# A causal power attention block: the weight survey moved from projection into attention, and more steps' denominators summed by DMA

### What does this kernel compute?

```python
q, k, v = jnp.split(h @ w_qkv, 3, axis=-1)             # 16 heads of 32
q, k = layernorm(apply_rope(q)), layernorm(apply_rope(k))
a = jnp.tril(jnp.einsum('bhnd,bhmd->bhnm', q, k) ** 4)
x = x + ga * (jnp.einsum('bhnm,bhmd->bhnd', a / a.sum(-1, keepdims=True), v) @ w_out)
h = layernorm(x) * (1 + cb) + sb
h = silu(h @ w_gate) * (h @ w_up)                      # 512 -> 2048
x = x + gb * (two_largest_of_four(h) @ w_down)
```

### What was edited?

The survey leaves projection, whose peeled steps become fewer (6 and 4 around the loop in place of 8 and 10). It now runs in attention in head groups 0 to 2, one weight a group: four loads of 1 MB into `feed` a group, each read by four reductions of 128x512 on VectorE, two steps apart. The all-reduce over partitions and the scales move to the last group. In chunks 3 to 6 `by_dma` takes steps with i % 3 == 1 in place of i % 4 == 2. The product with the inverse denominators comes four steps later. Gating of w_out and the slicing in the last chunk are spaced two steps apart.

```diff
-        weight_piece = [sb(f"weight_piece{i}", [P, 3, E]) for i in range(2)]
-        piece_max = sb("piece_max", [P, 16 * 3])
...
-        FIRST, PEELED, TAIL, LAST = -2, 8, NB - 10, NB + 2
+        FIRST, PEELED, TAIL, LAST = -2, 6, NB - 4, NB + 2
...
-                if surveys(s):
-                    t = s - SURVEY
-                    wait(dve, piece_loaded[par], (t - par) * (3 * 8) + 3 * 16)
-                    dve.tensor_reduce(piece_max[:, bass.ts(t, 3)], weight_piece[par][:, :, :], axis=AX.X, op=ALU.max,
-                                      apply_absolute_value=True).then_inc(surveyed, 1)
...
-        by_dma = [st for st in range(S) if st not in diagonals and steps[st][0] >= 2 and steps[st][1] % 4 == 2]
+        by_dma = [st for st in range(S) if st not in diagonals and
+                  (steps[st][1] % 3 == 1 if 3 <= steps[st][0] < NCH - 1 else steps[st][0] >= 2 and steps[st][1] % 4 == 2)]
...
-        NORMAL_AT = [chunk_end[j] + WEIGH_LAG + 7 for j in range(NCH)]
+        NORMAL_AT = [chunk_end[j] + WEIGH_LAG + 11 for j in range(NCH)]
+        SURVEY_AT = (52, 72, 92, 112)
+        SURVEYS = 3 * len(SURVEY_AT) * KT
...
-        HIGH_AT = [LAST_START + 9, LAST_START + 17]
+        HIGH_AT = [LAST_START + 10, LAST_START + 19]
         REST_AT = [LAST_START + 13, LAST_START + 21]
-        GATE_AT, SCALES_AT = 12, 60
+        GATE_AT, SCALES_AT = 40, 60
...
+            def load_weights(g, q):
+                wait(sp, surveyed, (g * len(SURVEY_AT) + q) * KT)
+                sp.sem_inc(load_open, 1)
+                sp.dma_start(weights[:, :, :], quarters[g][q]).then_inc(weights_loaded, 16)
...
-            starts += [(REST_AT[0] + 1.6, load_half, 2), (REST_AT[0] + 3.6, load_half, 3)]
-            starts += [(LAST_START + BPC * 3 + 3 + WEIGH_LAG + 1.5, load_rows, 0), (REST_AT[1] + 3.6, load_first_att, 0)]
+            starts += [(REST_AT[0] + 2.6, load_half, 2), (REST_AT[0] + 6.6, load_half, 3)]
+            starts += [(LAST_START + BPC * 3 + 3 + WEIGH_LAG + 1.5, load_rows, 0), (REST_AT[1] + 6.6, load_first_att, 0)]
+            surveys = [(at - 9.5, load_weights, q, 0) for q, at in enumerate(SURVEY_AT)]
...
-            pool.partition_all_reduce(sizes[:, :], keep["own_max"][:, :], channels=P, reduce_op=RMAX).then_inc(sizes_ready, 1)
...
+                if g == NG - 1:
+                    pool.wait_ge(own_ready, OWN)
+                    pool.partition_all_reduce(sizes[:, :], own_max[:, :], channels=P, reduce_op=RMAX).then_inc(sizes_ready, 1)
...
+            def survey(g, q, p):
+
+                dve.wait_ge(weights_loaded, (g * len(SURVEY_AT) + (q + 1)) * 16)
+                dve.tensor_reduce(piece_max[:, g, bass.ts(q * KT + p, 1)], weights[:, p, :], axis=AX.X, op=ALU.max,
+                                  apply_absolute_value=True).then_inc(surveyed, 1)
...
+                    for q, at in enumerate(SURVEY_AT):
+                        if g < 3 and (st - at) % 2 == 0 and 0 <= (st - at) // 2 < KT:
+                            survey(g, q, (st - at) // 2)
+                    if g == 2 and st == S - 1:
+                        own_sizes()
+                    if g == NG - 1 and st == SCALES_AT:
                         scales()
                     for w in range(2):
-                        if g == NG - 1 and 0 <= st - REST_AT[w] < KT:
-                            slice_rest(w, st - REST_AT[w])
+                        if g == NG - 1 and (st - REST_AT[w]) % 2 == 0 and 0 <= st - REST_AT[w] < 2 * KT:
+                            slice_rest(w, (st - REST_AT[w]) // 2)
```

More of the change, by code:

```diff
@@ L288, in projection_phase @@
         rest_stored = [sem(f"rest_stored{i}") for i in range(2)]
-        piece_loaded = [sem(f"piece_loaded{i}") for i in range(2)]
-        surveyed = sem("surveyed")
         w_out_loaded = sem("w_out_loaded")
@@ L298, in projection_phase @@
         qk_dst = qk_scr.rearrange("a (c p) n -> a p c n", p=P)
-        weight_rows = [ins[w].rearrange("(p k) n -> p (k n)", p=P) for w in ("w_gate", "w_up", "w_down")]
-        FIRST, PEELED, TAIL, LAST = -2, 8, NB - 10, NB + 2
[L306 to L311, removed]
+        FIRST, PEELED, TAIL, LAST = -2, 6, NB - 4, NB + 2
         def live(t):
@@ L359, in step @@
                         sp.dma_start(x_in[dst][:, :], x_v[t]).then_inc(x_loaded[dst], 16)
-                if surveys(s):
-                    t = s - SURVEY
-                    wait(sp, surveyed, t - 1)
-                    for n in range(3):
-                        sp.dma_start(weight_piece[par][:, n, :], weight_rows[n][:, bass.ts(t, E)]).then_inc(piece_loaded[par], 16)
                 if live(s):
@@ L479, in step @@
                     dve.tensor_scalar(x_shift[:, :], x_mv[:, 0:1], x_rstd[:, :], -1.0, ALU.mult, ALU.mult).then_inc(xshift_done, 1)
-                if surveys(s):
-                    t = s - SURVEY
-                    wait(dve, piece_loaded[par], (t - par) * (3 * 8) + 3 * 16)
-                    dve.tensor_reduce(piece_max[:, bass.ts(t, 3)], weight_piece[par][:, :, :], axis=AX.X, op=ALU.max,
-                                      apply_absolute_value=True).then_inc(surveyed, 1)
-            steps(dve, step)
[L487 to L491, removed]
+            steps(dve, step)
         @block.scalar
@@ L627, in attention_phase @@
         kept_scale = sb("kept_scale", [P, 1])
+        weights = keep["feed"][:, :].rearrange("p (k e) -> p k e", k=KT)
+        piece_max = sb("piece_max", [P, 3, NCH // 2 * KT])
+        own_max = keep["own_max"]
         raw_half = [keep["feed"][:, n * 2 * CHUNK:(n + 1) * 2 * CHUNK].rearrange("p (k n) -> p k n", k=HALF_ROWS) for n in range(2)]
@@ L679, in attention_phase @@
         first_att_loaded = sem("first_att_loaded")
+        weights_loaded = sem("weights_loaded")
+        surveyed = sem("surveyed")
+        own_ready = sem("own_ready")
         steps = [(j, i) for j in range(NCH) for i in range(BPC * (j + 1))]
@@ L779, in attention_phase @@
         PACKED_AT = [chunk_end[j] + WEIGH_LAG + 3 for j in range(NCH)]
-        NORMAL_AT = [chunk_end[j] + WEIGH_LAG + 7 for j in range(NCH)]
+        NORMAL_AT = [chunk_end[j] + WEIGH_LAG + 11 for j in range(NCH)]
+        SURVEY_AT = (52, 72, 92, 112)
+        SURVEYS = 3 * len(SURVEY_AT) * KT
+        OWN = 6
+        quarters = [ins[w].rearrange("(q p k) n -> q p (k n)", p=P, q=4).rearrange("q p (k e) -> q p k e", k=KT)
+                    for w in ("w_gate", "w_up", "w_down")]
         w_out = keep["w_out"][:, :].rearrange("p (k e) -> p k e", k=KT)
@@ L836, in store @@
                 sp.dma_start(att_dst[g, :, j * CHUNK:(j + 1) * CHUNK], att[j % 2][:, :]).then_inc(att_stored[j % 2], 16)
+            def load_weights(g, q):
+                wait(sp, surveyed, (g * len(SURVEY_AT) + q) * KT)
+                sp.sem_inc(load_open, 1)
+                sp.dma_start(weights[:, :, :], quarters[g][q]).then_inc(weights_loaded, 16)
             def load_half(g, n):
                 w, h = n // 2, n % 2
+                sp.wait_ge(surveyed, SURVEYS)
                 wait(sp, first_rest, n - 1)
@@ L874, in group @@
                 own = inside + (first if is_first(g) else later)
+                if g < 3:
+                    own += surveys
                 if g == NG - 1:
@@ L1045, in group @@
                     for w in range(2):
-                        if g == NG - 1 and u % HALVES == 1 and 0 <= st - HIGH_AT[w] < KT:
-                            slice_high(w, st - HIGH_AT[w])
+                        if g == NG - 1 and u % HALVES == 1 and (st - HIGH_AT[w]) % 2 == 0 and 0 <= st - HIGH_AT[w] < 2 * KT:
+                            slice_high(w, (st - HIGH_AT[w]) // 2)
             def slice_high(w, k):
@@ L1193, in turned_rest, with own_sizes @@
                     dve.tensor_tensor(turned_parts[:, 1, k, :], squares[:, k, :], turned_parts[:, 0, k, :], ALU.subtract)
+            def survey(g, q, p):
+                dve.wait_ge(weights_loaded, (g * len(SURVEY_AT) + (q + 1)) * 16)
+                dve.tensor_reduce(piece_max[:, g, bass.ts(q * KT + p, 1)], weights[:, p, :], axis=AX.X, op=ALU.max,
+                                  apply_absolute_value=True).then_inc(surveyed, 1)
+            def own_sizes():
+                dve.wait_ge(surveyed, SURVEYS)
+                dve.tensor_reduce(own_max[:, 0:3], piece_max[:, :, :], axis=AX.X, op=ALU.max).then_inc(own_ready, 3)
+                for n, src in ((3, cols[:, 3, :]), (4, cols[:, 2, :]), (5, keep["gate_b"][:, :])):
+                    dve.tensor_reduce(own_max[:, n:n + 1], src, axis=AX.X, op=ALU.max, apply_absolute_value=True).then_inc(own_ready, 1)
             def raise_step(g, st):
@@ L1228, in group @@
                             invert(g - 1, j)
-                    if is_first(g) and 0 <= st - GATE_AT < KT:
-                        gate_out(st - GATE_AT)
-                    if is_first(g) and st == SCALES_AT:
+                    if is_first(g) and (st - GATE_AT) % 2 == 0 and 0 <= st - GATE_AT < 2 * KT:
```

(7 more changed lines are left out.)

### What did one profiled run look like?

How to read it: one execution, slowest core, us unless ns; L and a number is a source line. 1 busy time by engine, 2 the same in 40 slices (tenths; PEclk the granted TensorE clock), 3 DMA queues, 4 the chain that set the end, 5 groups by cost and what they waited for, 6 DMA issues and landing times. The chain is left out here.

```text
span 2924.5 us, 58891 instructions
## 1 busy us (share of the span) xinstructions
PE 2788.7 (95%) x24336; PEld 1292.1 (44%) x24336; DVE 2086.9 (71%) x2166; ACT 1723.2 (59%) x2212; POOL 382.8 (13%) x267
## 2 busy tenths in 40 slices
PE   6999969999999999999999988899999999999997
PEld 3877823333333333333333323344444444444443
DVE  3788758988888888888898876764545455555553
ACT  3766668888889888988889874422222222222221
POOL 2888820000000000000000000000000000000000
PEclk8999979999999999999999998999999999999999
DMA  4465455557554584557655452210101010101000
GB/s 156 138 181 165 109 126 136 133 128 159 136 123 106 126 172 121 119 122 154 145 122 126 106 127 100 77 44 1 44 1 44 0 44 0 44 1 43 1 15 15
DMA packets 199945, 271.34 MB, mean 93 GB/s; under 512 B 94352, under 2 KB 143504, under 8 KB 185872
## 3 DMA queue, kind: packets, MB, share of 16 engines
q0 software_dynamic: 18432, 123.74, 18.8%
q1 hardware_dynamic: 181264, 143.99, 17.9%
HBM read 111.97 MB, written 42.20 MB: 53 GB/s over the span
## 5 line engine op out<-in xcount | busy, mean ns | idle before, releaser
L1035 ACT ACTIVATE squares<-pair_ps 128x1024 f32<-128x1024 f32 (+3 forms) x1152 | 1049.6, 961 | 126.1 <-PE pair_ps L912 118.3
L1206 DVE TENSOR_TENSOR powers<-squares 128x2048 f32<-128x2048 f32 x404 | 906.8, 2285 | 125.9 <-ACT squares L1035 124.1
L932 PE MATMUL pair_ps<-powers,shared 128*32 128x512 f32 (+3 forms) x4608 | 558.9, 560 | 16.1 <-ACT squares L1035 14.8
L950 PE MATMUL pair_ps<-powers,ones 128*32 128x512 f32 (+3 forms) x3744 | 445.1, 550 | 0.0
L1536 ACT ACTIVATE shared<-ring,unscale 128x512 f32<-128x512 f32 x128 | 87.9, 687 | 525.8 <-PE ring L1443 525.8
L912 PE MATMUL pair_ps<-q_stack,shared 128*32 128x512 f16 (+3 forms) x5120 | 362.0, 367 | 16.9 <-ACT squares L1035 14.1
L1457 PE MATMUL y_ps<-w_down,kept 128*128 128x512 f16 x1536 | 339.8, 381 | 10.6 <-DVE kept L1653 10.6
L1613 DVE SCALAR_TENSOR_TENSOR hid<-ring,unscale,shared 128x512 f32<-128x512 f32 x128 | 95.9, 749 | 299.1 <-ACT shared L1536 299.1
L912 PEld LDWEIGHTS pair_ps<-q_stack,shared 128*32 128x32 f16 x5120 | 138.7, 97 | 354.0 <-issue 272.4
L912 PE MATMUL pair_ps<-first_q,shared 128*32 128x512 f16 (+3 forms) x4096 | 283.0, 361 | 9.4 <-DVE ones L1101 7.6
L1457 PEld LDWEIGHTS y_ps<-w_down,kept 128*128 128x128 f16 x1536 | 151.0, 98 | 195.2 <-DVE kept L1653 11.1
(11 more groups left out here) (176 smaller groups left out, 3356.8 us busy)
## 6 DMA issues: line engine op xcount, KB each, us to landing
power_sum<-powers POOLq DMA_DIRECT2D x108, 1024.0 KB, 7.9
shared<-qk_scr SPq DMA_DIRECT2D x128, 128.0 KB, 5.0
x_in<-in_x SPq DMA_DIRECT2D x32, 256.0 KB, 3.0
v_scr<-v_out SPq DMA_DIRECT2D x32, 256.0 KB, 3.6
qk_scr<-qk_round SPq DMA_DIRECT2D x32, 256.0 KB, 2.5
qk_scr<-qk_rest SPq DMA_DIRECT2D x32, 256.0 KB, 2.4
first_q<-qk_scr SPq DMA_DIRECT2D x64, 128.0 KB, 3.2
shared<-v_scr SPq DMA_DIRECT2D x32, 256.0 KB, 6.6
```

Source lines behind the costliest of these rows:

```text
L932: mm = pe.matmul(sums_ps(j)[hh * D:(hh + 1) * D, 0, n0:], v_grp[:, i, hh * D:(hh + 1) * D], both(powers, st, POWBUF)[:, hh, n0:], start=(i ...
L950: mm = pe.matmul(sums_ps(j)[hh * D:(hh + 1) * D, 1, n0:], ones[:, :], both(powers, st, POWBUF)[:, hh, n0:], start=(i == 0), stop=(st == ch ...
L1035: act.activation(half(squares, u, SQBUF)[:, :, n0:], score_ps(u)[:, :, n0:], ACT.Square).then_inc(squares_ready, 1)
L1206: dve.tensor_tensor(pw[:, :, :], sq[:, :, :], sq[:, :, :], ALU.mult).then_inc(dve_powers, 1)
```

### What were the times without the change?

| | |
|---|---|
| median of 3 runs | 2928.69 us (2923.19 to 2933.91) |
| profiled execution: time, span | 2926.34 us, 2924.5 us |
| granted TensorE clock, mean | 0.981 |
| busy: TensorE, VectorE, ScalarE, GpSimd | 95%, 71%, 59%, 13% |
| survey: reductions on VectorE, mean of one | 16 of 128x1536, 1.753 us |
| last chunk: ScalarE (L1055) waits for a weight half | 6.9 us, once |

### Faster or slower?

Slower: a run takes 1.7% more time than it did.

The changed kernel takes 2977.41 us (median of 5 runs, 2975.64 to 2979.24) against 2928.69 us for the kernel before: 1.7% slower, a ratio of 1.0172 with the 95% interval 1.0156 to 1.0189. The profiled execution has a span of 2973.8 us and a mean granted TensorE clock of 0.973.

What follows compares the result with a forecast made beforehand. The prediction took TensorE to set the pace in attention. From 2928.7 us it took off 20 for denominator products and 4 for slicing, and added 9 for VectorE stalls: 2914 us, range 2893 to 2938 us.

Steps and rivals of the forecast that it cites:

- TensorE sets the pace, and six fewer sets of denominator products a group free 20 us: Attention: TensorE's matmuls hardly wait; 24 fewer sets of denominator products over four groups, 0.85 us each, save 20 us.
- The chain falls behind by about a microsecond per addition; VectorE stands 9 us in all: Attention, chunks 5 and 6: DMA additions lag about a microsecond each; VectorE stalled on tiles not yet freed costs 9 us.
- Rival in the prediction: Attention: additions take 9.6 us, chunks 3 to 6 wait, some 10 us a group, about 2950 us; chance of slower 0.18.
- The survey frees nothing in projection: Projection: qk products run at 11.70 us per 20 us with or without the survey, so removing it gains nothing.
- The survey mostly fits into VectorE's idle time in attention: Attention: 48 added reductions of about 0.6 us, 10 us a group, mostly fit VectorE's 33 us of idle time.
- The wider spacing in the last chunk gives 4 us: Last chunk: wider spacing of the slicing removes most of ScalarE's 6.9 us wait for a weight half, 4 us less.

### Why was the prediction wrong?

The prediction was 2914 us, faster; 2977 us was measured, 1.7% slower. **Main cause: the additions of powers by DMA are a serial chain.** Each is issued only after the one before has landed, one follows another every 9.3 us in the long chunks, and three steps of attention take 6.8 us. The rule of every third step put alone into the kernel before made it 1.9% slower (2980.76 against 2925.59 us). With that rule taken out of the changed kernel it was 0.5% faster than before (2913.6 us). With that rule in the kernel before, and the additions dealt to two independent chains in three of four head groups, the kernel took 2934.37 us; chunk 6 took 63.3 us there and 69.9 us in the group left with one.

Step by step:

- *TensorE sets the pace, and six fewer sets of denominator products a group free 20 us.* The price was about right and the conclusion not. The products' busy time fell by 22.7 us, and with two chains chunk 6 was 0.9 us shorter than before: two sets less at about 0.9 us each, one set more for the second sum. In the changed kernel the stalls at the chunk's end took more than that back.
- *The chain falls behind by about a microsecond per addition; VectorE stands 9 us in all.* This is the step that failed. The mechanism was named, its size was not: chunks 5 and 6 got 60.6 us longer. The lag was taken from 7.9 us, the median landing, against a third step every 7.1 us, and that median mixes two kinds of transfer. The trace of the kernel before keeps them apart by line, the first copy of a chunk (L1086) and the additions (L1090):

```profile
L1086 POOL DMA_DIRECT2D power_sum<-powers x24: 553/557/859, 436.5 to 1665.6; - x24
DMA to landing us min/median/max: 4.5/4.9/8.0
```

```profile
L1090 POOL DMA_DIRECT2D power_sum<-powers x84: 835/845/912, 447.4 to 1740.2; - x84
DMA to landing us min/median/max: 6.9/8.3/13.0
```

  An addition lands in 8.3 us in the median, and what counts is the distance of two issues that wait for one another, 9.0 to 9.8 us in chunk 5 of the kernel before. After the change it was 9.3 us. Against the 6.8 us of three steps there, that is 2.5 us per addition, not 1. The six additions of chunk 5 lie five such intervals apart, so the last is some 12 us late. VectorE needs a power tile again after eight steps, 18 us; less the 8.3 us of the addition itself, that leaves some 10 us of lag for nothing. By this estimate a lag of 1 us per addition would have cost nothing in a chunk, and 2.5 us overruns the slack by 2 or 3 us at its end. The trace has more: VectorE stands for 4.87 us, and then TensorE for 7.06 us before the sum. Why the estimate falls short was not worked out. The chain was already at its limit before the change (four steps are 9.1 us), and the 75.7 us that GpSimd waited for landings in one group were a sign of it. A wait of an idle engine costs nothing, but it shows that the chain has no slack left.
- *Rival in the prediction: additions take 9.6 us, chunks 3 to 6 wait for the chain, about 2950 us.* That was the right story; it was held to be the less likely one, and its price was too low: 10 us a group, where chunks 5 and 6 alone cost 15 us. (Its sum is not clear either: 10 us a group left after the gain would be 2969 us; 2950 us takes the gain off once more.) A lag of a chain adds up over the chunk. The granted clock took its part too: after 7 us of near idleness TensorE's granted clock was 0.56 and 0.76 in two windows of 5 us, which mix its levels of 1.2 and 2.4 GHz, and eight products took 1.94 in place of 1.03 us. How much of the 49 us is clock was not separated. The page "TensorE: Matmul & The Clock Gate" of the Trainium skill says, in its part on the clock gate, that an idle array falls back to half its clock, 1.2 GHz, and that activity brings 2.4 GHz back; the 0.56 and 0.76 in windows of 5 us, and 1.00 right after, agree with it.
- *The survey frees nothing in projection.* Wrong, by 6.7 us. From the first to the last of the 120 transposes of `xn` between 60 and 360 us, 287.3 us passed before the change and 280.6 us after it, and as many with every fourth step summed again. The rows read were busy times of the qk products in two windows of 20 us, and busy time doesn't hold the waits between tiles. The matmuls waited for `xn` 5.7 us in 7 times before and 0.3 us once after:

```profile
PE xT_ps L395 <- ACT xn L545: 5.7, 7, 1.7
```

```profile
PE xT_ps L378 <- ACT xn L518: 0.3, 1, 0.3
```

- *The survey mostly fits into VectorE's idle time in attention.* Right where the chain keeps pace: a reduction took 0.68 us in the median (0.6 had been said), and with every fourth step chunks 4 to 6 of the four groups together were 2.4 us longer than before. With the third-step rule, chunks 5 and 6 of groups 0 to 2 took 402.8 us with the survey and 384.0 us without it, 19 us that may be the loads sharing the DMA engines with a chain that is late; this was not tried apart.
- *The wider spacing in the last chunk gives 4 us.* It gave nothing: ScalarE's wait for a weight half fell from 6.9 to 3.9 us, but TensorE now waits 6.4 us for `feed`, whose load comes three steps later. The last chunk took 101.4 us, 100.1 before, and 99.9 with every fourth step summed again.
- *Not foreseen:* chunk 1 of groups 1 to 3 is 2.4 us longer (20.8 us), since ScalarE's totals wait for the product that now comes four steps later (7.0 us in 3 times). Chunk 2 of group 0 is 7.3 us shorter; the move of the gating and the later normalisation both act there, and which of them it was stays open.

The page "DMA: Bandwidth & Descriptors" of the Trainium skill says, in the section on two DMAs through the same engine, that a transfer which reads what an earlier one wrote must wait for that one's semaphore, and in its rules for kernel authors that an accumulating DMA must so wait. By that rule the wait between two additions to one sum has to stay; no run here dropped it. What loosened the chain here was a second destination, in the run with two chains.

### What carries over to other kernels?

Price a chain of dependent DMAs by the distance between two issues that wait for one another, in the densest stretch and by form of transfer, never by a median landing; compare it with the interval at which work is handed to it, and multiply the difference by the length of the chain. If it is near one already, put a second accumulator beside the first before asking for more. A projection of busy times over short windows doesn't show waits of a microsecond; sum the waits over the whole phase.

### What did the runs show of the hardware?

An accumulating transfer of 1 MB from SBUF to SBUF landed in 6.9 us at the least and 8.3 us in the median, a plain copy of the same tiles in 4.5 and 4.9 us. So an addition took 2.4 us more at the least and 3.4 us more in the median. The page "DMA: Bandwidth & Descriptors" of the Trainium skill gives, in its section on the anatomy of one DMA, a fit of 2.0 us and bytes over 436 GB/s for one DMA issued by GpSimd; by it a transfer of 1 MB is estimated at 4.4 us. The copies agree with that (4.5 us at the least), the additions do not (6.9 us). In the kernel with two chains the additions in chunk 5 of group 1 came 7.0 us apart and landed in 7.7 us in the median (7.3 to 8.8): they overlapped a little, and were not slower for it.
